# Explicit places for every step in every engine's order, and the weights' row in the shared bank

**Profile.** The page is one execution under the profiler, slowest core; times in us unless marked ns, Lnnn a source line. Parts: engine busy times, 40 slices in busy tenths (PEclk is TensorE's granted clock), DMA queues, the critical chain, the costliest instruction groups (busy, mean ns, idle before and its releaser), DMA issues.

```text
span 685.7 us, 12336 instructions
## 1 busy us (share of the span) xinstructions
PE 621.9 (91%) x3824; PEld 310.4 (45%) x3824; DVE 536.6 (78%) x1008; ACT 449.2 (66%) x942; POOL 499.2 (73%) x534
## 2 busy tenths in 40 slices
PE   8878899898999999898999999999999999899874
PEld 6654535353444535353544435353535444333441
DVE  3357879788898889797888988898898988857821
ACT  2356477685868767784868768786868686743321
POOL 0224877788797978879797978788897979786810
PEclk9999999999999999999999999999999999979997
DMA  3002533434353535444363634445353534353411
GB/s 94 1 17 46 115 72 79 88 83 96 81 110 69 109 77 110 80 90 92 80 109 62 113 79 108 87 87 100 91 94 63 109 77 98 74 108 78 63 32 31
DMA packets 148722, 55.76 MB, mean 81 GB/s; under 512 B 138008, under 2 KB 138512, under 8 KB 148656
## 3 DMA queue, kind: packets, MB, share of 16 engines
q1 hardware_dynamic: 148656, 54.97, 39.6%
HBM read 12.87 MB, written 4.32 MB: 25 GB/s over the span
## 4 chain that ended last, share of the span: by engine, by line
PE 33%; POOL 24%; issue 16%; DVE 10%; DMA 9%; ACT 7%; SPq 1%; POOLq 0%; ACTq 0%; DVEq 0%
PE pC L974 18%; POOL adj L389 10%; PE pS L930 5%; POOL adj L384 5%; DMA rbc<-rn_row 4%; DMA rn_row<-rnT 4%; ACT adj L527 2%; PE pB L775 2%; DVE kstat L607 2%; ACT ek L458 2%; POOL res L407 2%; PE pA L814 2%; POOL qn L348 2%; POOL xn L372 2%; DVE top L683 2%
## 5 line engine op out<-in xcount | busy, mean ns | idle before, releaser
L974 PE MATMUL pC<-adj,xt 128*64 128x512 f32 x992 | 233.1, 603 | 2.9 <-POOL adj L395 1.6
L389 POOL TENSOR_TENSOR adj<-maskT,adj 128x128 f32<-128x128 f16 (+3 forms) x127 | 163.5, 1287 | 27.0 <-DMA maskT<-mask 25.2
L683 DVE MAX8 top<-pS 128x8 f32<-128x1024 f32 x128 | 155.6, 1224 | 33.1 <-ACT adj L527 32.9
L701 DVE MATCH_REPLACE8 mask<-top,pS 128x1024 uint16<-128x1024 f32 x128 | 155.2, 1213 | 0.0
L930 PE MATMUL pS<-xn 64*128 64x512 f32 x256 | 146.9, 661 | 7.3 <-issue 6.5
L930 PE MATMUL pS<-xn,xsw 64*128 64x512 f32 x256 | 146.2, 662 | 2.9 <-DVE mask L701 2.9
L527 ACT COPY adj<-pS 128x1024 f32<-128x1024 f32 x128 | 128.3, 1003 | 30.3 <-PE pS L932 30.2
L384 POOL TENSOR_TENSOR adj<-maskT,adj 128x128 f32<-128x128 f16 (+6 forms) x111 | 128.4, 1157 | 0.0
L974 PEld LDWEIGHTS pC<-adj,xt 128*64 128x64 f32 x992 | 64.0, 137 | 103.3 <-issue 94.7
L395 POOL TENSOR_TENSOR adj<-adj,selves 128x128 f32<-128x128 f32 x127 | 58.5, 461 | 8.7
L932 PEld LDWEIGHTS pS<-mark,place 64*128 64x128 f16 x256 | 24.7, 97 | 77.3 <-issue 77.3
(11 more groups left out here) (154 smaller groups left out, 1097.0 us busy)
## 6 DMA issues: line engine op xcount, KB each, us to landing
xs<-x SPq DMA_DIRECT2D x32, 128.0 KB, 2.8
vbc<-v_row SPq DMA_DIRECT2D x32, 128.0 KB, 2.9
rbc<-rn_row SPq DMA_DIRECT2D x30, 128.0 KB, 2.9
xsw<-xn SPq DMA_DIRECT2D x30, 128.0 KB, 2.3
out<-res SPq DMA_DIRECT2D x30, 128.0 KB, 2.3
maskT<-mask SPq DMA_TRANSPOSE x128, 3.1
cst<-packed SPq DMA_DIRECT2D x1, 471.5 KB, 3.6
y1sw<-y SPq DMA_DIRECT2D x2, 128.0 KB, 2.3
```

What stands on the lines that cost most here:

```text
L389: pool.tensor_tensor(above, m[:, r, 0:r + 1, :].bitcast(F16), above, ALU.mult).then_inc(done["upper"], 1)
L683: dve.max(top[b % 2][:, r, 0:TOP], pS[r % 2][:, :]).then_inc(done["tile_top"], 1)
L701: dve.match_replace(out=mask[n % MASKS][:, :], in_to_replace=top[b % 2][:, r, 0:TOP], in_values=pS[r % 2][:, :], imm_value=ONE_BITS).then_ ...
L974: mm = pe.matmul(ps[h * C:(h + 1) * C, 0:H], xt[:, t % NJ, t // NJ, :], adj[b % 2][:, t, h * H:(h + 1) * H], start=(t == 0), stop=(t == NT ...
```

**Old kernel.**

- median of 3 runs: 688.77 us (685.97 to 689.89)
- profiled execution: span (no time of its own is listed beside the three above): 685.7 us
- TensorE matmul busy: 621.9 us, 91%
- VectorE busy: 536.6 us, 78%
- GpSimd busy: 499.2 us, 73%
- ScalarE busy: 449.2 us, 66%
- mean granted TensorE clock: 0.980

**Task.**

```python
x = x + _L0_conv_ref(_gn(x), ...)   # linear attention, 4 heads of 32, output projection, norm over the sample
x = x + _L1_conv_ref(_gn(x), ...)   # graph convolution on the 9 nearest tokens, twice

# in _L1_conv_ref
xn = xf / jnp.maximum(nrm, 1e-12)
sim = jnp.einsum('bnc,bmc->bnm', xn, xn)
val, idx = jax.lax.top_k(sim, K)                 # K = 9
v = val / (val.sum(axis=-1, keepdims=True) + 1e-06)
def gcn_apply(feat, w, b):
    xt = feat @ w
    neigh = jax.vmap(lambda t, i: t[i])(xt, idx)
    return jnp.einsum('bnkc,bnk->bnc', neigh, v) + b
# twice: gcn_apply, group norm over 4 groups, silu
```

**Change tried.**

`BEGINS` and `TIMES` are replaced by `PLACES`, a list of integers for each engine, stage, sample and step, so each sample can have an order of its own. The transposed row of weights moves from pC (pA for the last sample) to columns 256 to 383 of pB. The order of pB's uses is taken from TensorE's places, and each use waits until the one before it has been read out. The first aggregation waits for `g2_read` of the sample before instead of `vT_copied`. Fillers have new counts and places, and each names its bank; the waits for that bank stand ahead of the fillers. The adjacency of the last tile, on VectorE, is a stage of its own.

```diff
-BEGINS = [0, 40.3551, 80.6227, 121.0734, ...]
-TIMES = { "sync": ..., "tensor": { "attend": [62.5654, 65.5492, ...], ... } }
+PLACES = {
...
     "vector": {
...
+        "unit": [
...
+            [277, 283, 284, 287, 291, 293, 298, 301], [320, 326, 327, 330, 334, 336, 341, 344],
+        "tops": [
...
+            [100, 101, 108, 113, 116, 127, 134, 137, 149], [142, 143, 151, 156, 160, 170, 178, 180, 185],
...
+            [271, 272, 280, 286, 289, 299, 306, 309, 321], [314, 315, 323, 328, 332, 342, 350, 352, 364],
+        "convolve": [
...
+            [238, 251, 253, 257, 259, 274, 275, 279, 285], [281, 294, 296, 300, 302, 317, 318, 322, 335],
     "tensor": {
...
+        "neighbours": [
...
+            [584, 585, 586, 592, 594, 601, 607, 611, 613], [619, 620, 621, 625, 627, 633, 638, 639, 641]],
+        "convolve": [
...
+            [595, 596, 598, 599, 600, 602, 603, 605, 606, 609, 612, 614, 615, 616, 617, 618, 622, 623, 624, 626],
+            [628, 629, 630, 631, 632, 634, 635, 636, 637, 640, 642, 643, 644, 645, 646, 647, 648, 649, 650, 657],
+            [651, 652, 653, 654, 655, 656, 658, 659, 660, 661, 662, 663, 664, 665, 666, 667, 668, 669, 670, 671]],

 WARM = {
-    ("start", 0): 36, ("k", 0): 20, ("ekT", 0): 9, ("qT", 0): 9, ("att", 0): 7, ("at_mean", 0): 16, ("in_mean", 1): 6,
-    ("mi_mean", 0): 32, ("k", 1): 9, ("ss", 0): 8, ("att", 1): 6, ("sim1", 0): 2, ("mi_mean", 1): 24, ("k", 2): 9,
-    ("xt1", 1): 24, ("g1_mean", 14): 18, ("sim7", 15): 12, ("g2_mean", 14): 18, ("g1_mean", 15): 12, ("xt2", 15): 21,
-    ("a2_0", 15): 5, ("ky", 0): 18,
+    ("start", 0): (36, "pC"), ("k", 0): (23, "pA"), ("ekT", 0): (7, "pC"), ("ky", 0): (14, "pB"), ("qT", 0): (7, "pC"),
+    ("att", 0): (9, "pB"), ("k", 1): (12, "pA"), ("mi", 0): (14, "pB"), ("ss", 0): (14, "pB"), ("att", 1): (9, "pB"),
+    ("mi", 1): (9, "pB"), ("ss", 1): (5, "pB"), ("rnT", 1): (8, "pB"), ("sim0", 1): (14, "pS0"), ("att", 2): (9, "pB"),
+    ("g2", 13): (8, "pB"), ("g1", 14): (5, "pB"), ("xt2", 14): (14, "pC"), ("a2", 14): (5, "spare"),
+    ("g1", 15): (14, "pB"), ("xt2", 15): (14, "pC"), ("a2", 15): (5, "spare"), ("g2", 15): (14, "pB"),
 }
+PB_TURNS = [(use, b) for _, use, b in sorted((PLACES["tensor"][stage][b][step], use, b)
+                                             for (stage, step), use in PB_USES.items() for b in range(16))]

+        def turn(use, b):
+            place = PB_TURNS.index((use, b))
+            return emptied(*PB_TURNS[place - 1]) if place else (done["u_ready"], 1)

             def average(b, tag, ps, avg):
                 n = channels[tag]
+                pe.wait_ge(*turn(tag, b))
+                warm(tag, b)
                 pe.wait_ge(*of(f"{tag}_spread", b))

             def aggregate(b, xt, signal):
...
-                        if signal == "g1_ps":
-                            pe.wait_ge(*of("xt1_copied", b))
-                            pe.wait_ge(*of("vT_copied", b))
-                            pe.wait_ge(*of("vT_copied", b))
+                    if t == 0 and signal == "g1_ps":
+                        if b < B - 1:
+                            pe.wait_ge(*of("g2_read", b - 1))
+                        else:
+                            pe.wait_ge(*of("qh_copied", b))
+                        warm("a1", b)
+                        pe.wait_ge(*of("xt1_copied", b))

             def convolve(b):
                 yield
-                if b < B - 1:
-                    pe.wait_ge(*of("v_rec", b))
-                    pe.wait_ge(*of("g2_read", b - 1))
-                    pe.transpose(pC[0:NT, 0:P], vrec[b % 2][:, :], ident).then_inc(done["v_T"], 1)
+                pe.wait_ge(*turn("vT", b))
+                warm("vT", b)
+                pe.wait_ge(*of("v_rec", b))
+                pe.transpose(pB[0:NT, 2 * P:3 * P], vrec[b % 2][:, :], ident).then_inc(done["v_T"], 1)
```

More of the change, by code:

```diff
@@ L29 @@
 PACKED = CONST_PARTS + WEIGHT_PARTS + [(name, 1) for name in VECTORS]
-BEGINS = [0, 40.3551, 80.6227, 121.0734, 161.3839, 202.0138, 242.3515, 282.6959, 323.22, 363.5685, 404.1094, 444.49,
-          485.0099, 525.4191, 565.7534, 605.859]
-TIMES = {
+PLACES = {
     "sync": {
[L37 to L40, removed]
+        "attend": [
+            [0], [1], [2], [6], [7], [23], [25], [44], [53], [69], [104], [113], [115], [129], [143], [164]],
+        "unit": [
+            [3, 4, 5], [13, 14, 16], [28, 29, 31], [41, 42, 45], [57, 58, 60], [72, 73, 75], [86, 87, 89], [100, 101, 103],
+            [117, 118, 120], [132, 133, 135], [146, 147, 149], [161, 162, 165], [176, 177, 179], [190, 191, 193],
+            [204, 205, 207], [217, 219, 221]],
+        "neighbours": [
[7 rows of a table added]
+        "convolve": [
[3 rows of a table added]
@@ L41 @@
     },
     "gpsimd": {
[L43 to L48, removed]
+        "attend": [
+            [0, 1], [2, 8], [11, 31], [42, 63], [77, 95], [108, 128], [142, 161], [173, 193], [207, 227], [241, 260],
+            [274, 293], [308, 325], [341, 359], [372, 391], [407, 425], [441, 458]],
@@ L49 @@
+        "unit": [
[4 rows of a table added]
+        "weights": [
[16 rows of a table added]
+        "convolve": [
[3 rows of a table added]
     },
     "scalar": {
[L51 to L55, removed]
+        "attend": [
[8 rows of a table added]
@@ L56 @@
+        "unit": [
[6 rows of a table added]
+        "neighbours": [
[8 rows of a table added]
+        "itself": [
[8 rows of a table added]
+        "convolve": [
[6 rows of a table added]
     },
     "vector": {
[L58 to L61, removed]
@@ L62 @@
-        "convolve": [169.202, 185.4275, 187.9435, 195.0796, 196.2877, 204.2126, 204.2127, 210.5433, 214.5066],
+        "attend": [
[8 rows of a table added]
+        "unit": [
[8 rows of a table added]
+        "tops": [
[8 rows of a table added]
+        "masks": [
[8 rows of a table added]
+        "convolve": [
[8 rows of a table added]
+        "late": [
+            [], [], [], [], [], [], [], [], [], [], [], [], [], [], [], [675]],
     },
     "tensor": {
-        "attend": [62.5654, 65.5492, 67.2037, 68.7244, 73.8243, 73.8244, 77.4149, 81.5063, 83.5364],
-        "unit": [89.5299, 105.1846, 108.4477, 113.9005],
-        "neighbours": [120.8123, 120.8124, 120.8125, 126.4158, 128.8928, 136.0972, 148.5259, 153.586, 156.7714],
@@ L68 @@
-        "convolve": [168.6066, 170.1978, 174.6949, 174.695, 184.3296, 184.3297, 185.752, 186.2517, 186.2518, 192.0372,
-            197.0164, 199.0427, 199.0784, 199.0785, 199.0786, 201.3901, 204.1847, 204.1848, 204.1849, 207.7266],
+        "attend": [
[8 rows of a table added]
+        "unit": [
[4 rows of a table added]
+        "neighbours": [
[8 rows of a table added]
+        "convolve": [
[16 rows of a table added]
     },
@@ L74 @@
 WARM = {
-    ("start", 0): 36, ("k", 0): 20, ("ekT", 0): 9, ("qT", 0): 9, ("att", 0): 7, ("at_mean", 0): 16, ("in_mean", 1): 6,
-    ("mi_mean", 0): 32, ("k", 1): 9, ("ss", 0): 8, ("att", 1): 6, ("sim1", 0): 2, ("mi_mean", 1): 24, ("k", 2): 9,
-    ("xt1", 1): 24, ("g1_mean", 14): 18, ("sim7", 15): 12, ("g2_mean", 14): 18, ("g1_mean", 15): 12, ("xt2", 15): 21,
-    ("a2_0", 15): 5, ("ky", 0): 18,
-}
[5 rows of a table added]
+}
+PB_USES = {("attend", 0): "in", ("attend", 2): "yT", ("attend", 5): "ky", ("attend", 6): "m", ("attend", 8): "att", ("unit", 0): "at",
+           ("unit", 1): "mi", ("unit", 2): "ss", ("unit", 3): "rnT", ("neighbours", 0): "xt1", ("convolve", 0): "vT",
+           ("convolve", 9): "g1", ("convolve", 19): "g2"}
+PB_TURNS = [(use, b) for _, use, b in sorted((PLACES["tensor"][stage][b][step], use, b)
+                                             for (stage, step), use in PB_USES.items() for b in range(16))]
+EMPTIED = {"in": "in_veps", "yT": "yT_copied", "ky": "ky_copied", "m": "m_copied", "att": "att_copied", "at": "at_veps",
+           "mi": "mi_veps", "ss": "ss_read", "xt1": "xt1_copied", "vT": "vT_copied", "g1": "g1_veps", "g2": "g2_veps"}
 def column_of(parts, name):
@@ L229, in of_buffer, with emptied @@
             return (done[f"{name}{n % ring}"], each * (n // ring + 1)) if n >= 0 else (done["prepared"], PREPARED)
-        def row_read(b):
-            return of("xn_ready", 0) if b == 0 else of("rnT_copied", b - 1)
+        def turn(use, b):
+            place = PB_TURNS.index((use, b))
+            return emptied(*PB_TURNS[place - 1]) if place else (done["u_ready"], 1)
+        def emptied(use, b):
+            if use == "rnT":
+                return of("xn_ready", 0) if b == 0 else of("rnT_copied", b - 1)
+            return of(EMPTIED[use], b, 2 if use == "ss" else 1)
         def swapped(b):
@@ L243, in weave @@
                     steps = stage(b)
-                    next(steps)
-                    live += [(BEGINS[b] + at, steps) for at in TIMES[engine][stage.__name__]]
+                    next(steps, None)
+                    live += [(at, steps) for at in PLACES[engine][stage.__name__][b]]
             for _, steps in sorted(live, key=lambda e: e[0]):
```

(84 more changed lines are left out.)

**Predicted.** The prediction took TensorE to bound the middle of the kernel, with more to be had at the two ends. Its sum was 688.8 - 3 (start) - 7 (end) + 3 (middle) = 682 us, with a range of 667 to 696 us.

**Outcome.** The kernel now needs 2.4% less time.

The kernel after takes 671.48 us (median of 4 runs, 669.46 to 672.73), the kernel before, run beside it, 687.37 us. The ratio is 0.9757, with a 95% interval of 0.9716 to 0.9798: some 16 us faster. The profiled execution after took 671.18 us, with a span of 669.4 us. These are page lines of after: the span, and the busy time by engine.

What follows compares the result with a forecast made beforehand.

Steps and rivals of the forecast that it cites:

- Start: 3 us expected: Start: 9 fillers instead of 24 ahead of sample 1's third mean, none ahead of its first projection; 3 us off.
- Middle: 3 us of loss expected: Middle: the attention mean must wait for the weights' row's copy in pB, in some 14 samples; 3 us added in all.
- 0.2 us in each sample: Middle: the copy goes behind a MAX8 of 1.22 us, ending near 363.4 us; the mean waits about 0.2 us per sample.
- at most 1.7 us in 40 us: Middle, 220 to 260 us: TensorE is busy 38.27 of 40 us, so a new order gives back at most 1.7 us.
- Aggregation no longer waits for this copy, but it was waiting for the adjacency anyway: Middle: aggregation is freed from waiting for the weights' row's copy, but the adjacency held it anyway; no gain counted.
- End: 7 us expected: End: 5 us off for the clock and 2 us off for the order of the last samples.
- The 5 us for the clock: End, 600 to 620 us: granted clock averages 0.75, costing some 5 us; fillers at samples 13 and 14 regain it.
- the 2 us put down for the order: End: the new order keeps sample 15's similarities ahead of sample 14's mean; 2 us off.

**Why the prediction was right in its direction and wrong in where the time lay.**

**The main cause, as measured.** The gain belongs to orders, bank and fillers laid for each other. The new orders alone, with the old fillers and the old bank, took 689.5 us, nothing gained (ratio 1.0048): in their trace the middle is 8.3 us shorter, and the two ends are as much longer. On these orders the new fillers are worth 1.7 to 1.8% (some 12 us), at the two ends, and the new bank (pB for the row of weights) 1.1 to 1.2% (some 8 us). That is 20 us, and less the 3 us that the orders alone lose it is the measured gain of 16 us. In the old orders these parts brought no gain as tried: the new start fillers alone made the kernel before 1.3% slower (695.9 us, interval 0.4 to 2.2%), and the new bank with the new fillers 5.7% slower (725.1 us). The new bank alone was not tried there.

**Start: 3 us expected, 5.6 found, and not for the reason given.** The prediction took 3 us off because fewer fillers stand ahead of sample 1's mean and projection, whatever the order. This step failed. With the fewer fillers in the old order sample 2's row of lengths, the mark at which the start ends, came 7.0 us later (117.3 against 110.3 us). Between 62 and 74 us the granted clock of that run was 0.50, the lower of its two levels (1.2 and 2.4 GHz), after TensorE had been busy 5.7 of 8 us; sample 2's keys took 2.08 us there, where the next keys took 1.08 us at the full clock. How much of the 7.0 us is the clock's was not measured by itself. The Trainium skill ("TensorE: Matmul & The Clock Gate", section "HAM oscillation — how this bites in real kernels") tells of a kernel whose TensorE waits for data between batches, falls to the lower level and starts each next batch there. The kernel before with the fewer fillers agrees in one place: between 20 and 30 us its TensorE was busy 6.2 us, where the kernel before had 8.4, and from 30 to 38 us its granted clock was 0.57, where the kernel before had 1.00.

With the new order, which has sample 1's keys ahead of a mean of sample 0 (29.9 instead of about 36 us), and the old fillers the row of lengths came at 114.1 us; with both new at 104.8 us. So on the new order fewer fillers do give time back, 9.3 us and not 3. A batch of fillers has a price only as it stands on the chain of waits: 16.1 us of them were on the chain in the new order with the old counts, 0.87 us with the new. A part of this is again the clock (0.71 against 0.98 from 60 to 80 us).

**Middle: 3 us of loss expected, 7.8 us of gain found.** This is the step that failed most. The prediction charged the attention mean 0.2 us in each sample, because the copy of the weights' row goes behind a maximum of 1.22 us. The copy did go there, but the mean waited for it only 0.7 us in twelve samples, because TensorE was busy with an aggregation step until then. Against this loss the prediction set nothing. It saw that TensorE, busy 38.27 of 40 us, could gain at most 1.7 us in 40 us, and this bound held, but it put the gain at zero without looking at another engine's order. The largest wait to go was that for the queries scaled on GpSimd, 6.2 us. Moving these and the residual sum on GpSimd, with the store on SyncE moved to fit, took this wait away in the kernel before.

What each part is worth in the middle shows best in the median of its twelve samples, since single long samples, such as one of 40.1 us in the kernel before with a fall of the clock to 0.58 from 313 to 317 us, move the means by some tenths. The kernel before has 37.58 us, and 37.63 us with one pair of start steps exchanged. With the steps on GpSimd and SyncE moved it has 37.25 us, with all the new orders on the old bank 37.22 and 37.24 us (old and new fillers), and on the new bank 36.98 and 36.99 us. So of 0.6 us per sample some 0.33 us go with the GpSimd and SyncE steps (measured in the old order), 0.24 us with the bank, and next to nothing with the other moves or the fillers.

**"Aggregation no longer waits for this copy, but it was waiting for the adjacency anyway": wrong in the new order.** With the row put back in pC, TensorE waited 3.8 us in nine times for the copy, and the kernel took 679.9 us. In one sample of that run the last adjacency step ended at 391.7 us and the copy at 392.1 us, so the copy came last; in the kernel before the copy ended at 361.75 us and the adjacency at 362.1 us. For sample 15 alone the wait was 2.7 us.

**End: 7 us expected, 2.9 found.** The 5 us for the clock failed. Before, the granted clock was at 0.53 from 599 to 610 us, which is about 10 us at the lower level; TensorE had been busy 4.4 of the 5 us ahead. After, it was at 0.57 from 586 to 594 and from 624 to 628 us, again about 10 us, with TensorE busy 3.4 of the 4 us and 4.4 of the 6 us ahead. So the low stretch moved and did not get shorter. The last masks came 2.5 us nearer, which is about the 2 us put down for the order.

**The sum.** 682 us was 10.5 us too high; 671.5 us lay in the range, near its lower end. The three stages were off by 2.6, 10.8 and 4.1 us, the last against the other two. That the direction came out right is in part luck, since the middle, where almost half of the gain lay, had been forecast as a loss.

**What to carry to other kernels.**

A schedule over several in-order engines is one object: a step moved on one engine needs its partners moved on the others, or the gain turns into a wait elsewhere (78 us lost for want of moving a store). Price a filler by whether it stands on the chain of waits and by what the clock does without it, and a wait by what its engine has to do in the meantime, not by the time between the two events. When one engine is over 90% busy, its remaining waits still tell which other engine's order to look at.

**What the runs showed that had not been expected.**

SyncE's queue starts its transfers strictly in its own order here: with the result's store waiting at its head it issued nothing for some 10 us, while a transpose behind it had its mask ready for some 6 of them, and the kernel went from 686.2 to 764.8 us. And fewer fillers can cost more than more of them: taking some away lowered TensorE's busy time between 20 and 120 us from 85.5 to 80.1 us and made the kernel 9 us slower, with the granted clock at 0.66 in the worst stretch of 20 us (0.91 before).
